# Attention: a third slot of stacked queries and keys, maxima spread over half units, other score and value banks

### What is the reference?

```python
mod = (_silu(L0_c) @ L0_wmod).reshape(4, 6, 1, -1)
sa, ca, ga, sb, cb, gb = (mod[:, i] for i in range(6))
ga = (2 * (ga >= 0) - 1) * jnp.maximum(jnp.abs(ga), 0.25)
gb = (2 * (gb >= 0) - 1) * jnp.maximum(jnp.abs(gb), 0.25)
h = _layernorm(x) * (1 + ca) + sa
q, k = apply_rope(q, cos, sin), apply_rope(k, cos, sin)
logits = jnp.einsum('bhqd,bhkd->bhqk', q, k_ctx) / math.sqrt(dk) + mask   # causal
out = jnp.einsum('bhqk,bhkd->bhqd', softmax(logits), v_ctx)
x = x + ga * (out @ c_w.T)
x = x + gb * ffn(_layernorm(x) * (1 + cb) + sb)
# the same again for layer 1, with other weights
```

### What was edited?

The stacked queries and keys get a third slot, and part of those of batch b + 2 are stacked during batch b, with the first four of its maxima. The maxima are laid out anew, mostly one in a half unit. Of the ring of banks, scores of even units now use banks 0 and 1 and of odd units 2 and 3 (before 0 and 1, 1 and 2), and the products with the values use bank 4 alone (before 3 and 4 in turn). The norm's transpose, the queries and the output projection move by half a unit to two units. The modulation product is laid out on 128 partitions (four groups of 32 rows, 128 columns each) where it was 4 rows of 512, and what follows from it is changed to match.

```diff
@@ -64,6 +64,7 @@
 XA1 = 2 * R1
 NVAL = 6
 NMX = NH // 4 + NH // 2
+MW = 32
 EPS = 1e-5
 SCALE = HD ** -0.5
 LORA = 16.0 / 64.0
@@ -137,35 +138,40 @@
 
     def beside(L, b, u, first):
 
-        nk = -(-NKV[L] // 8)
-        if b + 1 < B:
-
-            steps = [[("stq", 0, 0)], [("stq", 0, 1)],
-                     [("stk", 0, i) for i in range(nk)], [("stq", 1, 0)],
-                     [("stq", 1, 1), 0], [("stk", 1, i) for i in range(nk)],
-                     [1, 2], [3], [4, 5], [6], [7, 8], [9], [10, 11], [], ["mT"], []]
-            if (L, b) == (0, 0):
-                steps = [[], [], [("stq", 0, 0)], [("stq", 0, 1), ("stk", 0, 0)], [("stq", 1, 0), 0], [("stq", 1, 1), 1],
-                         [("stk", 1, 0), 2], [3], [4, 5], [6], [7, 8], [9], [10, 11], [], ["mT"], []]
-            for step in steps[2 * u + 1 - first]:
+        k0, k1 = ([("stk", j, i) for i in range(-(-NKV[L] // 8))] for j in range(TB))
+        q0, q1 = ([("stq", j, i) for i in range(2)] for j in range(TB))
+        following, after_next = [[] for _ in range(2 * NH // 2)], [[] for _ in range(2 * NH // 2)]
+        if b + 2 < B:
+            after_next[11:16] = [q0[:1], q0[1:], k0, [0, 1], q1[:1] + [2, 3]]
+        if b + 1 < B and b > 0:
+            following[0:13] = [q1[1:], k1, [4], [5], [6], [7], [8], [], [9], [], [10, 11], [], ["mT"]]
+        elif b == 0 and L == 1:
+            following[0:14] = [q0[:1], q0[1:], k0, q1[:1] + [0], q1[1:] + [1], k1 + [2], [3], [4, 5], [6], [7, 8],
+                               [9, 10], [11], [], ["mT"]]
+        elif b == 0:
+            following[2:15] = [q0[:1], q0[1:] + k0, q1[:1] + [0], q1[1:] + [1], k1 + [2], [3, 4], [5], [6, 7], [8],
+                               [9, 10], [11], [], ["mT"]]
+        at = 2 * u + 1 - first
+        for ahead, steps in ((1, following), (2, after_next)):
+            for step in steps[at]:
                 if step == "mT":
-                    job("mT", L, b + 1)
+                    job("mT", L, b + ahead)
                 elif isinstance(step, int):
-                    maxima(L, b + 1, step, step + 1)
+                    maxima(L, b + ahead, step, step + 1)
                 else:
                     kind, j, i = step
-                    job(kind, L, b + 1, j, i)
-            if b > 0 and (u, first) == (0, False):
-                values(L, b + 1)
+                    job(kind, L, b + ahead, j, i)
+        if b + 1 < B and b > 0 and (u, first) == (0, False):
+            values(L, b + 1)
         if b + 2 < B:
             if L == 0 and (u, first) == (0, True):
                 job("st", b + 2, banks=[])
             if (u, first) == (1, True):
                 norm(L, ATT, b + 2)
-            if (u, first) == (2, False):
+            if (u, first) == (2, True):
                 job("xT", L, ATT, b + 2)
-            if (u, first) in ((3, True), (6, False)):
-                queries(L, b + 2, u // 6)
+            if (u, first) in ((2, False), (4, False)):
+                queries(L, b + 2, u // 4)
         if L == 1 and b in (1, 2) and first and u < 6:
             job("sw", 6 * (b - 1) + u, banks=[])
         if L == 1 and b == 0 and first:
@@ -197,13 +203,13 @@
         for g in range(B * units + 1):
             b, u = g // units, g % units
             if b < B:
-                job("T", L, b, u, banks=[u % 2, u % 2 + 1])
+                job("T", L, b, u, banks=[u % 2 * 2, u % 2 * 2 + 1])
                 beside(L, b, u, True)
             if g and u % 2 == 0:
                 b2, q2 = (g - 2) // units, (g - 2) % units // 2
-                job("pv", L, b2, q2, banks=[3 + q2 // 2])
+                job("pv", L, b2, q2, banks=[4])
             if b < B:
-                if u == 1 and b > 0:
+                if u == 2 and b > 0:
                     job("op", L, b - 1)
                 beside(L, b, u, False)
 
@@ -480,7 +486,7 @@
         down_high = sb("down_wide_high", [P, IC1, WIDE], F32R)
         sb("gate_bcast_end", [P, 3 * P], F32)
         modT = sb("modT", [P, 2, 8, B], F32)
-        scT = sb("silu_cT", [P, 2, DC, B], F32)
+        scT = sb("silu_cT", [P, 2, DC, MW], F32)
         stats = sb("stats", [P, TB, 6], F32)
         mv = sb("mean_var", [P, 8, TB, 2], F32)
         ve = sb("var_eps", [P, 8, TB], F32)
@@ -616,11 +622,18 @@
 
         vpad = [carve(arena, q * TB * NH * P, (TB, NH, QW))[0] for q in range(2)]
         late_pr, at = carve(arena, TB * NH * (P + QW), (2, 3 * S))
-        one_half, _ = carve(arena, at, (2, QW))
+        one_half, at = carve(arena, at, (2, QW))
+        late_k, at = carve(arena, at, (NH // 2, S), BF16)
+        assert at <= 2 * TB * NH * P
+        late_q, at = carve(arena, TB * NH * QW, (NH, S), BF16)
+        early_k, at = carve(arena, at, (NH // 2, S), BF16)
+        assert at <= TB * NH * P
         at = 2 * TB * NH * P
         qk_at = at
         qT, at = carve(arena, at, (2, NH, S), BF16)
         kT, at = carve(arena, at, (2, NH, S), BF16)
+        qT = [qT[:, 0, :, :], qT[:, 1, :, :], late_q]
+        kT = [[kT[:, q, 0:NH // 2, :], kT[:, q, NH // 2:NH, :]] for q in range(2)] + [[early_k, late_k]]
         pr_at = at
         pr, at = carve(arena, at, (2, 3 * S))
         pr = [pr[:, 0, :], pr[:, 1, :], late_pr[:, 0, :], late_pr[:, 1, :]]
@@ -642,14 +655,13 @@
         mparts = mwide[:, :, 0:TB * 3 * NH].rearrange("p b (j s h) -> p b j s h", j=TB, s=3)
         mT, at = carve(arena, at, (2, S), BF16)
         mT = mT[0:KROWS]
-        gate4, at = carve(arena, at, (2, 2, D))
-        gate4 = gate4[0:B]
+        gate4, at = carve(arena, at, (2, 2, P))
         small["wo1"], at = carve(arena, at, (DC, D))
         gate[0], at = carve(arena, at, (B, D))
         assert at <= AR, at
 
         wmod, at = carve(wreg, 0, (2, DC, 6 * D))
-        modr = [carve(wreg, at + w, (6 * D,))[0] for w in (0, 6 * D)]
+        modr = [carve(wreg, at + w, (3, P))[0] for w in (0, 3 * P)]
 
         kt_at = qk_at + NH * S
         hid0, _ = carve(arena, kt_at + 2 * 2 * D, (2, 2 * S))
@@ -815,6 +828,15 @@
 
             return (b + L) % 2
 
+        def stacked(L, b):
+
+            return (L * B + b) % 3
+
+        def keys_of(L, b, h):
+
+            g = h * NKV[L] // NH
+            return kT[stacked(L, b)][g // 8][0:NPART * HD, g % 8, :]
+
         def unit(L, b, u):
             return (L * B + b) * (NH // 2) + u
 
@@ -880,10 +902,14 @@
 
             def save_gates(L):
                 sp.wait_ge(gates_ready, L + 1)
-                sp.dma_start(gates_dram[L].rearrange("g b d -> b g d"), gate4[:, L, :, :]).then_inc(gates_saved, 16)
+                for half in range(2):
+                    for c in range(DC):
+                        rows = MW * (2 * half + c)
+                        sp.dma_start(gates_dram[L, half, :, c * P:(c + 1) * P],
+                                     gate4[rows:rows + B, L, half, :]).then_inc(gates_saved, 16)
 
             def spread_gates(L):
-                sp.wait_ge(gates_saved, 16 * (L + 1))
+                sp.wait_ge(gates_saved, 64 * (L + 1))
                 for half in range(2):
                     sp.dma_start(gate[half][:, :, :], gates_dram[L, half].unsqueeze(0).broadcast_to((P, B, D)))\
                         .then_inc(gate_landed, 16)
@@ -956,15 +982,17 @@
                     pe.wait_ge(silu_ready, L + 1)
                     need(pe, f"wmod{L}_{i}")
                     for c in range(DC):
-                        last = mm(pb[0:B, :], scT[:, L, c, :], wmod[:, L, c, i * 512:(i + 1) * 512],
-                                  start=c == 0, stop=c == DC - 1)
+                        for j in range(4):
+                            last = mm(pb[MW * j:MW * (j + 1), 0:P], scT[:, L, c, :],
+                                      wmod[:, L, c, i * 512 + j * P:i * 512 + (j + 1) * P],
+                                      start=c == 0, stop=c == DC - 1, skip_group_check=True)
                 elif kind == "mt":
                     L, half = key
                     need(pe, "identf")
                     after(pe, "mod", (L, 2 * half))
-                    for q, col in enumerate(range(3 * D * half, 3 * D * half + 4 * P, P)):
-                        last = nc.tensor.transpose(pb[:, q * B:(q + 1) * B], modr[L][0:B, col:col + P],
-                                                   small["identf"][0:B, 0:B])
+                    for q in range(1 + half):
+                        last = nc.tensor.transpose(pb[:, q * P:(q + 1) * P], modr[L][:, half + q, :],
+                                                   small["identf"][:, :])
                 elif kind == "xT":
                     L, half, b = key
                     st = step_of(*key)
@@ -1011,8 +1039,8 @@
                     for q in range(nh):
                         h = i * nh + q
                         last = mm(pb[:, q * nk:(q + 1) * nk],
-                                  qT[0:NPART * HD, slot(L, b), h, j * P:(j + 1) * P],
-                                  kT[0:NPART * HD, slot(L, b), h * NKV[L] // NH, 0:nk],
```

(28 more changed lines are left out.)

### What did one profiled run look like?

The page is one execution under the profiler, slowest core; times in us unless marked ns, Lnnn a source line. Parts: engine busy times, 40 slices in busy tenths (PEclk is TensorE's granted clock), DMA queues, the critical chain, the costliest instruction groups (busy, mean ns, idle before and its releaser), DMA issues.

```text
span 705.2 us, 13635 instructions
## 1 busy us (share of the span) xinstructions
PE 635.5 (90%) x5008; PEld 516.9 (73%) x5008; DVE 486.2 (69%) x948; ACT 350.0 (50%) x613; POOL 288.0 (41%) x356
## 2 busy tenths in 40 slices
PE   7978989879999989999889798889897999999994
PEld 4456757658888767787758476677776899999994
DVE  3787676477665678567666756665795788888883
ACT  2343624345554443743718374434563556665652
POOL 2341220015444266334314342010255677777743
PEclk9989999989999999999989999999998999999998
DMA  8517000000000000000520000039565766776750
GB/s 294 155 46 331 2 2 1 2 1 2 1 1 0 1 1 1 1 1 0 198 88 17 1 17 1 17 110 374 197 210 212 248 198 187 183 197 198 202 129 6
DMA packets 22643, 67.61 MB, mean 96 GB/s; under 512 B 4782, under 2 KB 9278, under 8 KB 22066
## 3 DMA queue, kind: packets, MB, share of 16 engines
q0 software_dynamic: 9952, 31.01, 15.3%
q1 hardware_dynamic: 12626, 35.72, 14.4%
HBM read 50.97 MB, written 16.66 MB: 96 GB/s over the span
## 4 chain that ended last, share of the span: by engine, by line
PE 35%; DVE 17%; DMA 5%; issue 4%; ACT 4%; POOL 1%; SPq 0%; POOLq 0%; DVEq 0%; ACTq 0%
PE psum L1201 10%; PE psum L1099 4%; DVE gate_up L1805 3%; PE psum L1174 3%; PE psum L1064 3%; DMA lora_rows_dram<-lora_rows_out 3%; PE psum L985 2%; PE psum L1116 2%; DVE hidden_split L1821 2%; DVE lora_b_split L1782 1%; PE psum L994 1%; DVE arena L1598 1%; ACT arena L1229 1%; PE psum L1073 1%; PE psum L1206 1%
## 5 line engine op out<-in xcount | busy, mean ns | idle before, releaser
L1099 PE MATMUL psum<-hT_split,wgu_split 128*128 128x512 f32 x408 | 103.2, 403 | 1.6 <-issue 1.3
L1311 ACT ACTIVATE arena<-psum 128x768 f32<-128x768 f32 x64 | 51.8, 809 | 77.1 <-PE psum L1046 76.9
L1099 PEld LDWEIGHTS psum<-hT_split,wgu_split 128*128 128x128 f32 x408 | 76.1, 192 | 17.9 <-issue 2.4
L1229 ACT ACTIVATE arena<-psum 96x1024 bf16<-96x1024 bf16 (+4 forms) x80 | 62.6, 810 | 38.7 <-PE psum L985 24.6
L1930 POOL TENSOR_TENSOR wgu_split<-expert_weights,wgu_split 128x512 fp32r<-128x512 f32 (+1 forms) x34 | 43.8, 1290 | 91.3 <-ACT wgu_split L1347 91.3
L1201 PE MATMUL psum<-down_wide_high,hidden_split 128*128 128x320 f32 x322 | 74.8, 319 | 0.2 <-DVE hidden_split L1821 0.2
L1577 DVE TENSOR_REDUCE arena<-psum 128x2 f32<-128x512 f32 (+1 forms) x96 | 60.9, 679 | 19.3 <-PE psum L1013 19.1
L1116 PE MATMUL psum<-wd_split,hidden_split 128*128 128x256 f32 (+1 forms) x408 | 59.6, 296 | 1.0 <-DVE hidden_split L1695 1.0
L1064 PE MATMUL psum<-arena 128*32 128x256 f32 (+1 forms) x1024 | 50.6, 340 | 5.7 <-ACT arena L1311 5.7
L1903 POOL COPY arena<-arena 128x512 bf16<-128x512 bf16 x16 | 9.9, 618 | 111.9 <-DVE arena L1571 111.9
L1116 PEld LDWEIGHTS psum<-wd_split,hidden_split 128*128 128x128 f32 (+1 forms) x408 | 53.1, 191 | 2.8 <-issue 2.0
(11 more groups left out here) (217 smaller groups left out, 1520.0 us busy)
## 6 DMA issues: line engine op xcount, KB each, us to landing
expert_weights<-in_wgu SPq DMA_DIRECT2D x1, 4224.0 KB, 13.6
lora_rows_dram<-lora_rows_out SPq DMA_DIRECT2D x8, 512.0 KB, 5.2
lora_b<-in_wb SPq DMA_DIRECT2D x8, 448.0 KB, 4.4
gate_rows_dram<-base_rows_out SPq DMA_DIRECT2D x8, 448.0 KB, 4.9
up_rows_dram<-base_rows_out SPq DMA_DIRECT2D x7, 448.0 KB, 2.9
expert_weights<-in_wmod SPq DMA_DIRECT2D x6, 512.0 KB, 7.1
expert_weights<-in_wd SPq DMA_DIRECT2D x1, 2176.0 KB, 18.4
expert_weights<-in_wbase SPq DMA_DIRECT2D x1, 1792.0 KB, 10.1
```

What stands on the lines that cost most here:

```text
L1099: last = mm(pb, wgs[:, n % 2, w, c, int(kind == "u"), :], hTs[:, d, c, :], start=t == 0, stop=t == len(terms) - 1)
L1229: nc.scalar.activation(dst, src, ACT.Copy).then_inc(done[kind], 1)
L1311: nc.scalar.activation(pr[n % 4], src, ACT.Exp, scale=SCALE).then_inc(done[kind], 1)
```

### What were the times without the change?

| what | us |
|---|---|
| median of 3 runs | 707.49 |
| the profiled execution, its own time | 707.01 |
| its span in the profile | 705.2 |
| busy over the span: TensorE / VectorE / ScalarE / GpSimd | 635.5 / 486.2 / 350.0 / 288.0 |
| attention of layer 0, 46 to 148 us, TensorE busy in four stretches | 22.20 + 23.64 + 23.92 + 20.72 of 26 + 26 + 26 + 24 |
| attention of layer 1, 337 to 460 us, TensorE busy in four stretches | 24.64 + 28.04 + 27.88 + 25.36 of 30 + 30 + 31 + 32 |
| the rest: 0 to 46, 148 to 337, 460 to 705 us, TensorE busy | 36.6 of 46, 178.9 of 189, 223.7 of 245 |

### What was predicted before the run?

The prediction took TensorE to have the least slack in both attention stages. It summed 707.5 - 12.5 (attention waits) + 4 (first batches) - 2.5 (prologue) to 696.5 us, between 689 and 703.5.

### Faster or slower?

Slower: a run takes 1.8% more time than it did.

The changed kernel takes 719.63 us (median of 4 runs, 716.69 to 723.14), the kernel before 706.89 us beside it (4 runs): 1.018 times as long, 95% interval 1.011 to 1.024. The profiled execution took 717.23 us, with a span of 715.2 us and a mean granted clock of 0.946, where it was 0.968 before.

The account below looks back on a forecast made before the run.

Parts of the forecast that it names:

- TensorE has the least slack in attention, and most of its idle time has names: Both attention stages: TensorE idle for 11.5 of 102 us in layer 0 and 17.1 of 123 us in layer 1.
- About 9 of 13.3 us on the maxima go, 2 of 3.4 us on copies, the 1.4 us of the projection: Attention: TensorE's waits on VectorE's maxima, ScalarE's copies and VectorE's division shrink, 12.5 us off in all.
- The transpose starts two half units earlier: Attention: the maxima's transpose starts two half units earlier in most batches; no separate size given.
- Give back 4 us for a busier VectorE in the first batch: First batch of each layer: four more maxima on a VectorE busy for 20.11 of 26 us, 4 us given back.
- A bank pair per unit adds nothing that a long wait shows: Attention scores: a bank pair for each score unit adds nothing that a long wait shows; no gain counted.
- one bank for values waits for the reciprocal at sixteen handovers: Attention values: waits of 1.75 us, 28 us at most, 7 us expected, about 712 us; slower had 0.05.
- The prologue gives 2.5 us: Prologue: VectorE's copy of each of six modulation products falls from 0.67 to about 0.2 us, 2.5 us off the start.

### Why was the prediction wrong?

The main cause of the loss: the change puts the second rope of a batch that is needed much later ahead of the last maxima and their parts in VectorE's order, while the transpose that needs those parts keeps its place two half units behind them in TensorE's. TensorE waits 4.70 us in the second batch of layer 0 and 7.31 us in that of layer 1, and works on at half the clock for some microseconds. Moving the second queries behind the parts in that one batch brought the kernel from 719.6 to 709.3 us, more than half of the 17.2 us that the attention part of the change costs. More than half of the rest lies in the first batch of each layer, and it was a matter of order too. With the second queries behind the parts there as well, one job of the stacking moved from the end of a batch to the start of the next, and the transpose two half units later, the kernel took 700.4 us, where the kernel before takes 705 to 707 us.

- *TensorE has the least slack in attention, and most of its idle time has names.* Right, and the runs bear it out: moving one job of VectorE behind what TensorE waits for moved the time by 10 us.
- *About 9 of 13.3 us on the maxima go, 2 of 3.4 us on copies, the 1.4 us of the projection.* These went, and more: 13.3 fell to 2.6 us, and no wait of the scores for a copy or of the projection for the division is listed any more, though 2.2 us of waits for a copy are new at the maxima. But the step took removed waits for removed time. A wait at one instruction shows that VectorE is behind there; spreading the maxima does not take anything off VectorE, whose busy time was 486.2 us before and is 485.4 us now. The lateness came out at another instruction that needs VectorE, 18.8 us at the transpose (2.9 us of them in the prologue, where the modulation part alone brings them).
- *The transpose starts two half units earlier, listed among what the change improves and given no cost.* This is the step that failed. It looked at where the transpose and the maxima moved and not at what else moved in between: the second queries went from unit 6, behind the parts, to unit 4, ahead of the last two maxima, and the residual of the projection came a unit later into the same stretch. That makes 18.7 us of VectorE in one piece. The second rope alone is 5.5 us of it, most of the 7.31 us wait. With VectorE's order left alone and the transpose placed three half units later the kernel took 708.3 us.
- *Give back 4 us for a busier VectorE in the first batch.* Too small. The first batch of layer 0 took 6 us longer and that of layer 1 11 us, the two last batches together 4.2 and 6.5 us less: about 7 us net over both layers. The second batch, where the forecast gave nothing back, took 1.8 and 4.6 us longer, with the two longest waits in it. The heavier load by itself is not what costs this: with the order mended and all four maxima still in the first batch, the kernel took 700.4 us.
- *A bank pair per unit adds nothing that a long wait shows.* True of the kernel before, where the scores wait 2.0 us in three pieces for the exponential; probably false of the changed one. With the old banks put back the changed kernel took 724.0 us, and its scores waited 10.5 us in 17 pieces for the exponential. The times of the two kernels are not clearly apart, so the gain of the banks rests on the trace. A small wait can grow once other waits around it are gone.
- *The way it could end slower: one bank for values waits for the reciprocal at sixteen handovers.* This mechanism did not show: such waits are 0.9 us in all, and with the old banks put back the kernel was no faster, 724.0 us. That this way out, at 712 us, lies on the same side as the measured time is luck.
- *The prologue gives 2.5 us.* Right in sign, a little small: alone it took the kernel to 702.4 us, 3.9 us less. The term priced VectorE's copy alone, which fell from 0.67 to 0.28 us. The products, which it left out, fell from 11.1 to 3.7 us of TensorE's time, and this counts: the first queries already start 2.1 us earlier (9.97 against 12.03 us), before any maximum, and 1.2 us of that is the first product.
- *The clock* was missing from the sum. The granted clock reads 0.50 for 6 us after the long stall, so this stall cost more than its length. Over the whole span the mean granted clock fell from 0.968 to 0.946.

The Trainium skill, "PSUM — Partial Sum Buffer", section "Engine vs sequencer instructions", says that VectorE's queue is a strict FIFO and that matmuls start in program order. By that rule the last maxima cannot pass a rope queued ahead of them, nor other matmuls pass a waiting transpose; the trace agrees, with 18.7 us of VectorE in one piece and nothing on TensorE for 7.31 us.

### What carries over to other kernels?

When jobs are moved in a list that fixes the order on every engine, check each pair of producer and consumer again: what slow work of another stage now stands between the producer's last input and its output, and how much work the consumer's engine has left before it must wait. Work for a batch further ahead belongs behind the results that the next batch needs, not ahead of them. A wait on a busy engine can be a symptom of its order: spreading the requests moves the wait to the next one unless the order changes too.

### What did the runs show of the hardware?

Half a granted clock also followed a shorter stall, the 2.91 us that TensorE waits for the parts of the maxima at the end of the prologue. The two stretches of the changed kernel, the stall and what follows it:

```profile
31.80:34.70 2.90, 0.00 (x0) 0.03 (x1) 2.76 (x9) 0.45 (x2) 0.00 (x0) 0.94 0.55 192
34.70:44.00 9.30, 7.25 (x47) 5.65 (x48) 8.49 (x23) 4.85 (x6) 5.47 (x12) 0.50 0.00 1
```

That this stall is the cause is not shown. The kernel before has only 0.69 us of wait at that transpose, and its clock falls as well, some microseconds later:

```profile
40.00:44.00 4.00, 2.07 (x20) 1.48 (x17) 3.63 (x9) 2.49 (x3) 1.97 (x5) 0.82 0.01 4
44.00:48.00 4.00, 2.43 (x21) 2.24 (x22) 3.79 (x11) 1.26 (x2) 3.21 (x6) 0.50 0.00 0
```

These products with few rows are much quicker when they are cut into column groups: the first modulation product of the changed kernel has 16 matmuls of 128 columns within 0.70 us, where the kernel before has 4 of 512 columns, as many columns in all, in 1.88 us; the granted clock reads 1.00 there in both. The product in the kernel before, then product and copy in the changed one, from the timelines:

```profile
7.15 1.88 PE L959 MATMUL psum<-expert_weights,silu_cT 128*4 128x512 f32 x4 [1.40 <-DMA expert_weights<-in_wmod]
...
6.84 0.70 PE L986 MATMUL psum<-expert_weights,silu_cT 128*32 128x128 f32 x16 [0.34 <-DMA expert_weights<-in_wmod]
7.61 0.29 DVE L1545 COPY expert_weights<-psum 128x128 f32<-128x128 f32 x1 [0.37 <-PE psum L986]
```

The Trainium skill, "TensorE: Matmul & The Clock Gate", section "Part 3: Packing small matmuls — row/col tiling", says that matmuls in different column groups of the array run at the same time. The trace agrees: the six products took 3.7 us, where they took 11.1 us before.
